# Recommendation tower on one core: ten selected tables, another order of steps, and one-input compares for the one-hots

**Profile.** The page is one execution under the profiler, slowest core; times in us unless marked ns, Lnnn a source line. Parts: engine busy times, 40 slices in busy tenths (PEclk is TensorE's granted clock), DMA queues, the critical chain, the costliest instruction groups (busy, mean ns, idle before and its releaser), DMA issues.

```text
span 150.4 us, 3690 instructions
## 1 busy us (share of the span) xinstructions
PE 111.4 (74%) x1608; PEld 96.9 (64%) x1608; DVE 77.3 (51%) x146; ACT 65.1 (43%) x112; POOL 73.5 (49%) x72
## 2 busy tenths in 40 slices
PE   5814993196393399959989799989974389658694
PEld 5703781174372378749978689889964279347592
DVE  0069912790972999899970997390000800006200
ACT  4266089706808934950734343543151114510131
POOL 4777778777877762785676297792000000000000
PEclk9996599569779659986999999999997869999869
DMA  1899984454651757911022001200000000000000
GB/s 20 202 385 351 342 327 146 92 182 131 208 171 55 184 188 179 371 40 57 21 53 57 17 22 39 57 17 17 0 4 4 0 4 0 0 4 4 0 0 1
DMA packets 6401, 14.87 MB, mean 99 GB/s; under 512 B 2417, under 2 KB 2929, under 8 KB 6386
## 3 DMA queue, kind: packets, MB, share of 16 engines
q1 hardware_dynamic: 4338, 10.45, 21.4%
q0 software_dynamic: 2048, 4.20, 9.9%
HBM read 14.64 MB, written 0.00 MB: 97 GB/s over the span
## 4 chain that ended last, share of the span: by engine, by line
PE 58%; ACT 15%; issue 11%; DVE 9%; DMA 5%; SPq 0%; DVEq 0%; ACTq 0%
PE picked L577 15%; PE picked L581 14%; PE mlp L633 10%; PE gram L607 8%; PE mlp L643 5%; ACT hi L378 5%; DMA ids_all<-in_ids_rows 4%; DVE square L536 4%; ACT embT L389 3%; ACT onehot_act L415 3%; DVE onehot L497 3%; PE rowsT L592 2%; PE mlp L623 1%; ACT embT L399 1%; DMA ids_sb<-in_ids 1%
## 5 line engine op out<-in xcount | busy, mean ns | idle before, releaser
L364 POOL DMA_INDIRECT rows_sb<-in_tbl,ids_sb x64 | 72.7, 1136 | 28.4 <-issue 18.3
L577 PE MATMUL picked<-onehot,hi 128*128 128x256 f32 (+1 forms) x120 | 42.4, 377 | 19.1 <-issue 16.1
L497 DVE TENSOR_TENSOR onehot<-ids_all,number_i 128x512 fp32r<-128x512 int32 x78 | 48.6, 691 | 7.6 <-DMA ids_all<-in_ids_rows 7.6
L581 PE MATMUL picked<-onehot,lo 128*128 128x256 f32 (+1 forms) x120 | 40.6, 361 | 3.2 <-DVE lo L482 3.2
L577 PEld LDWEIGHTS picked<-onehot,hi 128*128 128x128 f32 x120 | 26.6, 221 | 23.1 <-issue 17.4
L581 PEld LDWEIGHTS picked<-onehot,lo 128*128 128x128 f32 x120 | 26.6, 222 | 5.7 <-DVE lo L482 3.5
L482 DVE TENSOR_TENSOR lo<-raw,hi 128x1024 fp32r<-128x1024 f32 (+2 forms) x12 | 14.0, 1200 | 15.6 <-ACT hi L378 15.6
L415 ACT ACTIVATE onehot_act<-ids_all,minus 128x256 fp32r<-128x256 int32 (+1 forms) x22 | 12.5, 598 | 17.8 <-PE picked L581 16.6
L607 PE MATMUL gram<-embT 128*32 128x27 f32 x1024 | 12.2, 199 | 6.7 <-issue 6.5
L633 PE MATMUL mlp<-featsT,w_sb 128*128 128x128 f32 x96 | 15.3, 328 | 1.6 <-ACT featsT L456 1.6
L607 PEld LDWEIGHTS gram<-embT 128*32 128x32 f32 x1024 | 10.8, 114 | 8.5 <-issue 7.8
(11 more groups left out here) (31 smaller groups left out, 81.0 us busy)
## 6 DMA issues: line engine op xcount, KB each, us to landing
raw<-in_tbl SPq DMA_DIRECT2D x8, 512.0 KB, 3.7
raw<-in_tbl SPq DMA_DIRECT2D x3, 640.0 KB, 7.7
ids_all<-in_ids_rows SPq DMA_DIRECT2D x2, 768.0 KB, 5.4
rows_sb<-in_tbl,ids_sb POOLq DMA_INDIRECT x64, 3.4
ids_all<-in_ids_rows SPq DMA_DIRECT2D x2, 512.0 KB, 9.4
w_sb<-in_w SPq DMA_DIRECT2D x1, 768.0 KB, 5.7
w_sb<-in_w SPq DMA_DIRECT2D x1, 512.0 KB, 6.8
ids_all<-in_ids_rows SPq DMA_DIRECT2D x1, 256.0 KB, 5.8
```

Source lines behind the costliest of these rows:

```text
L364: pool.indirect_dma_start(rows_sb[:, n % ROWS_RING, x, :], None, tables[f], bass.IndirectOffsetOnAxis(ap=ids_sb[:, t, f:f + 1], axis=0),). ...
L497: dve.tensor_tensor(onehot[:, n % ONEHOT_RING, :].rearrange("p (x s) -> p x s", s=count), ids_all[:, at * PART:at * PART + count].unsqueez ...
L577: pe.matmul(picked[:, u % 2, at:at + count], hi[:, table_columns(k, c, c + 1)], ones[:, x * count:(x + 1) * count], start=(c == 0), stop=F ...
L581: final = pe.matmul(picked[:, u % 2, at:at + count], lo[:, table_columns(k, c, c + 1)], ones[:, x * count:(x + 1) * count], start=False, s ...
```

**Starting point.**

| | before |
|---|---|
| time, median of 3 runs (us) | 153.19 (151.25 to 154.05) |
| the profiled execution's own time (us) | 152.54 |
| its span in the trace (us) | 150.4 |
| mean granted TensorE clock | 0.875 |
| TensorE busy, of the span | 111.4 us, 74% |
| VectorE, ScalarE, GpSimd busy (us) | 77.3, 65.1, 73.5 |

**Computes.**

```python
e = jnp.stack([tbl_0[ids[:, 0]], ..., tbl_26[ids[:, 26]]], axis=1)     # 512 x 27 x 128
dot = jnp.einsum('bnd,bmd->bnm', e, e)
z = dot.reshape(512, 27 * 27)[:, idx]                                  # the 351 pairs i < j
h = jnp.concatenate([z, dense_ctx], axis=1)                            # 512 x 367
h = jnp.maximum(h @ W_top1 + b_top1, 0.0)                              # 512 wide
h = jnp.maximum(h @ W_top2 + b_top2, 0.0)                              # 256 wide
y = h @ W_top3
```

**Modification.** Ten tables are selected instead of 11, four of them for all samples, and 17 are looked up, in five groups of 3 or 4 per tile; there are now 10 units, 7 of them early. The list of steps also holds when one-hots are made ("make") and tables are split ("split"); a unit is read right after its last product, a gram comes in four parts, and the steps of neighbouring tiles are interleaved. VectorE's one-hots use `tensor_scalar` with the chunk's number as a scalar per partition, one instruction for each chunk, and signal every second piece; ScalarE makes two pieces in each unit, with one Relu for both. Rings change, the first ids are loaded before the wait for `ids_sb`, and the ten filler products ahead of the last features are gone. The diff, without its plain renumberings:

```diff
--- before.py
+++ after.py
@@ -23,11 +23,11 @@
-NS = 11
+NS = 10
 SMALLEST = sorted(range(NF), key=lambda f: (ROWS[f], f))[:NS]
-FULL = 5
+FULL = 4
 SELECTED = SMALLEST[:2] + SMALLEST[8:] + SMALLEST[2:8]
@@ -50,14 +50,10 @@
...
-ACT_PIECES = [2 if len(tables) == 1 else 1 for tables, _, _ in UNITS]
-DVE_PIECES = [FIRST_PIECE[u] + p for u in range(NU) for p in range(len(UNIT_PIECES[u]) - ACT_PIECES[u])]
-FIRST_DVE = [FIRST_PIECE[u] - sum(ACT_PIECES[:u]) for u in range(NU + 1)]
-ACT_MADE = [FIRST_PIECE[u] + p for u in range(NU)
-            for p in range(len(UNIT_PIECES[u]) - ACT_PIECES[u], len(UNIT_PIECES[u]))]
-DISTANCES = [sum(BATCH // UNITS[u][2] * min(max(a - sum(ACT_PIECES[:u]), 0), ACT_PIECES[u]) for u in range(NU))
-             for a in range(len(ACT_MADE) + 1)]
-FIRST_ACT = [sum(ACT_PIECES[:u]) for u in range(NU + 1)]
+ACT_PIECES = 2
+DVE_PIECES = [FIRST_PIECE[u] + p for u in range(NU) for p in range(len(UNIT_PIECES[u]) - ACT_PIECES)]
+DISTANCES = [sum(ACT_PIECES * BATCH // count for *_, count in UNITS[:u]) for u in range(NU + 1)]
+FIRST_DVE = [FIRST_PIECE[u] - ACT_PIECES * u for u in range(NU + 1)]
@@ -65,8 +61,8 @@
...
 PER_BANK = 4
-LOOKUP_GROUPS = [list(range(g, min(g + PER_BANK, NL))) for g in range(0, NL, PER_BANK)]
-NG = len(LOOKUP_GROUPS)
+NG = -(-NL // PER_BANK)
+LOOKUP_GROUPS = [list(range(g * NL // NG, (g + 1) * NL // NG)) for g in range(NG)]
@@ -74,6 +70,7 @@
...
 HALF = GROUPS // 2
+PARTS = 4
@@ -116,28 +113,27 @@
...
 ONEHOT_RING = 8
-ACT_RING = 3
-RAW_RING = 3
-ROWS_RING = 7
+ACT_RING = 2
+RAW_RING = 4
+ROWS_RING = 6
 WARM_UP = 14
-KEEP_WARM = 10
 IDS_BLOCKS = 2 * FULL + (NS - FULL)
-IDS_PIECES = [(0, 2, 0, None), (2, 6, 2, None), (6, 10, 6, None), (10, IDS_BLOCKS, 10, None),
+IDS_PIECES = [(0, 2, 0, None), (2, 4, 2, None), (4, 2 * FULL, 4, None), (2 * FULL, IDS_BLOCKS, 2 * FULL, None),
               (0, NS - FULL, IDS_BLOCKS, (NS - FULL) // 2 - 1)]
...
     if k < FULL:
-        return (k + 1) // 2, 2 * k
+        return min(k, 2), 2 * k
     return (3, FULL + k) if first == 0 else (4, k - FULL)
-UNIT_LOOKUPS = [1, 0, 1, 1, 1, 1, 1, 1]
+UNIT_LOOKUPS = [1, 0, 1, 1, 1, 1, 2]
@@ -165,38 +161,78 @@
...
+    def gram(t, *parts):
+        order.extend(("gram", t, part) for part in parts)
+
+    def split_for(u):
+        order.extend(("split", k) for k in range(NS) if FIRST_UNIT[k] == u)
+
+    def make(u):
+        order.append(("make", u))
+
+    make(0)
+    split_for(0)
+    split_for(1)
+    make(1)
+    split_for(2)
     for u in range(EARLY_UNITS):
+        split_for(u + 3)
         select(u)
+        if u + 2 <= EARLY_UNITS:
+            make(u + 2)
         transpose(UNIT_LOOKUPS[u])
-    steps(0, ("gram", 0))
-    select(8, 0, 4)
-    steps(0, ("gram", 1), ("pack",))
-    select(8, 4)
+    a, b, c = range(EARLY_UNITS, NU)
+    gram(0, 0)
+    select(a, 0, 2)
+    gram(0, 1)
+    select(a, 2, 4)
+    gram(0, 2)
+    select(a, 4, 6)
+    make(b)
+    gram(0, 3)
+    steps(0, ("pack",))
+    select(a, 6)
     transpose()
+    select(b)
     steps(0, ("features",))
-    steps(1, ("gram", 0))
-    steps(0, ("layer1", 0))
-    steps(1, ("gram", 1), ("pack",))
-    steps(0, ("layer1", 1))
+    transpose(2)
+    steps(0, ("layer1", 0), ("layer1", 1))
+    gram(1, 0)
+    steps(0, ("layer2", 0))
+    gram(1, 1)
+    steps(0, ("layer2", 1))
     transpose()
-    steps(0, ("layer2", 0), ("layer2", 1))
-    select(9, 0, 4)
+    gram(1, 2)
     steps(0, ("layer3",))
-    select(9, 4)
+    make(c)
+    gram(1, 3)
+    steps(1, ("pack",))
+    transpose()
+    select(c)
+    transpose(len(lookups) - NG)
     steps(1, ("features",))
+    gram(2, 0)
+    steps(1, ("layer1", 0))
+    gram(2, 1)
+    steps(1, ("layer1", 1))
+    gram(2, 2)
     transpose()
-    steps(1, ("layer1", 0), ("layer1", 1))
-    select(10, 0, 4)
-    steps(1, ("layer2", 0), ("layer2", 1))
-    select(10, 4)
+    steps(1, ("layer2", 0))
+    gram(2, 3)
+    steps(2, ("pack",))
+    steps(1, ("layer2", 1))
+    transpose()
     steps(1, ("layer3",))
-    transpose(2)
-    steps(2, ("gram", 0), ("gram", 1), ("pack",))
-    transpose()
-    steps(2, ("features",), ("layer1", 0), ("layer1", 1))
+    transpose(len(lookups))
+    gram(3, 0)
+    steps(2, ("features",))
+    gram(3, 1)
+    steps(2, ("layer1", 0))
+    gram(3, 2)
+    steps(2, ("layer1", 1))
+    gram(3, 3)
+    steps(3, ("pack",))
     steps(2, ("layer2", 0), ("layer2", 1), ("layer3",))
-    transpose(len(lookups))
-    steps(3, ("gram", 0), ("gram", 1), ("pack",), ("warm",))
     steps(3, ("features",), ("layer1", 0), ("layer1", 1), ("layer2", 0), ("layer2", 1), ("layer3",))
...
@@ -321,9 +357,9 @@
...
             sp.dma_start(ids_sb[:, :, :], ids).then_inc(ids_in, 16)
+            load_ids(0)
             sp.wait_ge(ids_in, 16)
             load_table(0)
-            load_ids(0)
             load_table(1)
@@ -403,45 +439,42 @@
...
                 tables, first, count = UNITS[u]
+                r = u % ACT_RING
                 act.wait_ge(ids_all_in[ids_at(tables[-1], first)[0]], 16)
-                for p in range(len(UNIT_PIECES[u]) - ACT_PIECES[u], len(UNIT_PIECES[u])):
-                    k, c = UNIT_PIECES[u][p]
+                if u >= ACT_RING:
+                    act.wait_ge(piece_used, FIRST_PIECE[u - ACT_RING + 1])
+                for p in range(ACT_PIECES):
+                    k, c = UNIT_PIECES[u][p - ACT_PIECES]
                     size = SIZES.index(CHUNKS[k])
                     _, at = ids_at(k, first)
-                    a = FIRST_ACT[u] + p - (len(UNIT_PIECES[u]) - ACT_PIECES[u])
-                    if a >= ACT_RING:
-                        act.wait_ge(piece_used, ACT_MADE[a - ACT_RING] + 1)
                     for x in range(BATCH // count):
-                        act.activation(onehot_act[:, a % ACT_RING, x * count:(x + 1) * count],
+                        column = p * BATCH + x * count
+                        act.activation(onehot_act[:, r, column:column + count],
                                        ids_all[:, at * PART:at * PART + count], ACT.Abs,
                                        bias=minus[:, size, c + x:c + x + 1]).then_inc(distance_done, 1)
-                    act.wait_ge(distance_done, DISTANCES[a + 1])
-                    act.activation(onehot_act[:, a % ACT_RING, :], onehot_act[:, a % ACT_RING, :], ACT.Relu,
-                                   bias=1.0, scale=-1.0).then_inc(onehot_act_done, 1)
+                act.wait_ge(distance_done, DISTANCES[u + 1])
+                act.activation(onehot_act[:, r, :], onehot_act[:, r, :], ACT.Relu,
+                               bias=1.0, scale=-1.0).then_inc(onehot_act_done, 1)
...
             act.wait_ge(negated, len(SIZES))
-            split_hi(0)
-            onehots_act(0)
-            split_hi(1)
             for step in SCHEDULE:
-                if step[0] == "select":
+                if step[0] == "split":
+                    split_hi(step[1])
+                elif step[0] == "make":
+                    onehots_act(step[1])
+                elif step[0] == "select":
                     _, u, first, last = step
                     if last == len(UNIT_PIECES[u]):
-                        if u + 1 < NU:
-                            onehots_act(u + 1)
-                        for k in range(2, NS):
-                            if FIRST_UNIT[k] == u + 2:
-                                split_hi(k)
                         read_selected(u)
...
                 elif step[0] == "gram":
-                    _, t, half = step
-                    if half == 0:
+                    _, t, part = step
+                    if part == 1:
                         act.wait_ge(gram_full, 2 * t + 1)
@@ -486,18 +519,20 @@
...
                 dve.wait_ge(ids_all_in[ids_at(tables[-1], first)[0]], 16)
-                for p in range(len(UNIT_PIECES[u]) - ACT_PIECES[u]):
+                for p in range(0, len(UNIT_PIECES[u]) - ACT_PIECES, 2):
                     k, c = UNIT_PIECES[u][p]
...
                     n = FIRST_DVE[u] + p
-                    x = BATCH // count
+                    x = 2 * BATCH // count
                     if n >= ONEHOT_RING:
-                        dve.wait_ge(piece_used, DVE_PIECES[n - ONEHOT_RING] + 1)
-                    dve.tensor_tensor(onehot[:, n % ONEHOT_RING, :].rearrange("p (x s) -> p x s", s=count),
-                                      ids_all[:, at * PART:at * PART + count].unsqueeze(1).broadcast_to([P, x, count]),
-                                      number_i[:, size, c:c + x].unsqueeze(2).broadcast_to([P, x, count]),
-                                      ALU.is_equal).then_inc(onehot_done, 1)
+                        dve.wait_ge(piece_used, DVE_PIECES[n + 1 - ONEHOT_RING] + 1)
+                    r = n % ONEHOT_RING
+                    columns = onehot[:, r:r + 2, :].rearrange("p r (x s) -> p (r x) s", s=count)
+                    for y in range(x):
```

(49 more changed lines are left out.)

**Effect.** Change in run time: -17.1%.

The changed kernel takes 126.37 us (median of four, 125.14 to 126.61) against 152.38 us (median of four, too; 153.19 ahead is of three); the ratio is 0.829, 95% interval 0.821 to 0.837. The profiled execution took 126.61 us, its span is 124.6.

The account below looks back on a forecast made before the run. It took TensorE as the bound, not full up to about 60 us through waits on ScalarE, nearly full from about 70 us until two serial tails. Sum: 153.2 - 10 - 5 - 3 - 4 + 6 = 137 us, range 131 to 147.

Parts of the forecast that it names:

- the order, taken at 5 + 3 + 4 us: Early units, start and tail: earlier reads and one-hots win 5 us, earlier ids and compare 3, quartered grams 4.
- ScalarE's late reading of finished units: Early units, 20 to 50 us: TensorE's missing 12.86 us are waits on ScalarE, which reads finished units late.
- The start, taken at 3 us: Before the first products: ids asked for before the first wait and a compare with one tensor input take 3 us off.
- The tail, taken at 4 us: Serial chain of tile 2: grams interleaved in quarters put it, with its 1.87 us transpose, under other products, 4 us.
- The dropped table, taken at 10 us: TensorE's early units: twenty 512-column products fewer, at about 0.53 us each, 10 us.
- run beside: Dropped table's price: four more transposes and four more gathers of 1.136 us run beside the other work.
- The allowance of 6 us for new waits: Set against the gains: ScalarE makes two pieces in every unit, gathers and compares may disturb each other; 6 us.
- The way to the other side: VectorE and GpSimd: compares and gathers exclude each other, run end to end; 151 us, up to 157; one chance in ten.
- Their speed matters little by itself: VectorE's compares, 48.6 us before, bound only half-batch units and would fit under TensorE even at the old cost.

**Why the prediction was right in its direction and wrong in its size.**

**The main cause.** The new order of steps is the gain. With it alone (11 tables, two-input compare, the early load of ids and the rings that go with it) the kernel took 124.0 us against 152.4 us, 28.4 us less. About half of that is one wait of VectorE's one-hots: taking it out of the old kernel by one exchange of two steps took 13.4 us off. The dropped table and the one-input compare together, put on top of the order as the change has them, end at 126.4 us, 2.4 us more. The four kernels with the new order, in us (those with 11 tables have three raw buffers, those with 10 have four):

| | two-input compare | one-input compare |
|---|---|---|
| 11 tables | 124.0 (122.7 to 125.1) | 122.1 (119.1 to 123.1) |
| 10 tables | 121.6 (121.1 to 122.2) | 126.4 (125.1 to 126.6) |

**The step that failed: the order, taken at 5 + 3 + 4 us** (5 for units that are read and one-hots that are made earlier, 3 for the start, 4 for the tail). In the trace of the order alone the start is 4.4 us shorter, the stretch from there to the first gram 14.6 us (48.6 against 63.2), and the tail 10.5. The prediction saw 12.86 us of idle TensorE between 20 and 50 us and gave 5 of them to the order, since it took the waits for ScalarE's late reading of finished units. That wait was misread: the chain of waits has ScalarE's rows in front of each gap (before unit 2 a read that ends at 28.2 us, the first product at 29.4), but what TensorE waited for was VectorE's order. The one-hots of a unit queued behind the low part of the table after it, and that waited for ScalarE's high part. Exchanging those two steps in the old kernel, and nothing else, took 13.4 us off (139.0 us), with ScalarE's late reads as they were. The remedy was among those that the prediction named: the new list leaves the one-hots behind a low part, but makes both a unit earlier, and with the order alone VectorE has no pause from 20 to 50 us. Its worth was set too low. An earlier high part on ScalarE, the other way to end that wait, was not tried by itself.

**The start, taken at 3 us,** was worth 5.1 us in the changed kernel (the first product with a low part at 8.35 us, not 13.45).

**The tail, taken at 4 us** for grams interleaved in quarters, was worth more, and the changed kernel doesn't get all of it. With the order alone the stretch from the first gram to the end is 63.2 us (57.7 to 120.9), against 73.7 before: 10.5 us. In the changed kernel it is 71.3 us, as the last gathers come too late; without 15 of the last tile's 17 gathers it is 65.2. Which of the steps in the tail gives the 10.5 us (the quartered grams, the interleaved tiles, the filler products left out) is not shown.

**The dropped table, taken at 10 us.** In the old order it gave 3 to 10 us (146.2 us, runs from 142.6 to 149.0). In the new order it gave 2.4 us with the two-input compare and cost 4.3 us with the one-input compare. The prediction priced twenty products at 0.53 us, a mean of durations that overlap, many of them at the lower clock (0.82 granted from 20 to 50 us); without gaps, at the full clock, they follow each other at 0.23 us, 4.6 us for the unit. Of these the first gram moved by 1.0 us (54.3 to 53.3 us), since without the unit TensorE stands 5.74 us before the next one: its one-hots again stand behind a low part that waits, here for the load of its table. The exchange was not tried in the new order. And the prediction let four more gathers "run beside", while they are at the end of the chain: with 11 tables and the one-input compare the last gather starts at 93.5 us, with ten at 97.5.

**The allowance of 6 us for new waits** (ScalarE's two pieces in each unit; gathers and compares that disturb each other) has no one counterpart. With the two-input compare back the changed kernel took 121.6 us, so the one-input compare cost 4.8 us; what ScalarE's two pieces cost is not shown. That 6 us comes near to the 6.4 us that 15 of the last tile's gathers cost (120.0 us without them) is luck: the sum has no term for gathers at the end of the chain.

**The way to the other side** (compares and gathers exclude each other and run end to end, 151 us or more) is there in a small measure. With the two-input compare back the mean gather fell from 1103 to 1050 ns, and the last transposes started at 97.2 us and not 100.0. The wait itself (4.15 against 1.64 us) is about half of the 4.8 us. The rest lies behind it, 24.6 against 22.0 us from the last transposes to the end, where the granted clock was lower: 0.74 from 97 to 110 us, against 1.00. The length of the wait alone does not settle the clock: in the kernel with 11 tables and the one-input compare the granted clock of the same window was 0.64, behind a wait of 1.86 us.

**"Their speed matters little by itself"**, said of VectorE's compares, does not hold. With 11 tables and the two-input compare VectorE was busy in all of the 30 us from 20 to 50, and the faster compare brought the first gram from 57.7 to 54.3 us; what that is worth in the kernel's time is not clear (124.0 to 122.1 us, with ranges that overlap). With ten tables VectorE had room and the early units waited for a table load, the first gram stayed (52.8 and 53.3 us), and only the price in gathers was left, 4.8 us. The dropped table and the faster compare both relieve the early units, and each makes the gathers end later: the last one starts at 91.5 us with neither, at 93.5 with the faster compare, at 94.6 with the dropped table and at 97.5 with both. The dropped table helps alone, the faster compare perhaps, and both together cost more than they bring.

**What to carry to other kernels.**

When an engine has a gap, look at what the instruction behind the gap reads, and follow that engine's own queue: here one-hots stood behind a step that a later unit needs, and one exchange was worth 9% of the time. An engine whose rows end last before the gap need not be the one that is waited for. Price a step by its spacing at the pace that the new stage will have, and ask which engine becomes the end once the first limit is gone; an engine that "runs beside", as the gathers did, can be the next limit after 20 us are won. Here two remedies for the same limit didn't add up, but their side costs did.

**What the runs showed of the hardware.**

A gather can stay on GpSimd far longer than usual while VectorE works without a pause. In the ten-table kernel in the old order one took 19.35 us, from 47.15 to 66.5 us, and VectorE's row of two-input instructions ended at 65.7 us; most of its other gathers took 0.94 us. It isn't always so: in the changed kernel VectorE ran from 35.8 to 54.6 us without a pause, with 52 one-input compares, and the gathers that began beside it from 37 us on took 0.95 us each, while one at 77.18 us took 3.72 us beside a row of 12 compares that began at 76.86. With the two-input compare put back the gather at that place took 3.47 us beside six compares, so the long ones do not come with the one-input compare alone. What decides it was not tried. The Trainium skill (SBUF — State Buffer, "Who interferes with whom") has a one-input VectorE instruction that uses both its ports, and a GpSimd instruction, block each other; it has one with two SBUF inputs contend with a GpSimd instruction that reads SBUF, but infers that `tensor_tensor` leaves a gather's descriptors alone. The first agrees with the longer mean gather, 1103 against 1050 ns, and not with the gathers of 0.95 us; the inference does not agree with the 19.35 us.

The one-input compare gains much at 512 elements and little at 256: eight of 512 took 3.25 us in a row, against 5.03 us for eight two-input ones. Forty of 256, which make 20 pieces, took 12.65 us in a row in the changed kernel, against 12.51 us for 20 two-input compares of 512 in the kernel with the order alone; twelve of 256 took 3.22 us, against 3.68 us for six two-input ones. The single durations (482 ns for 512 one-input elements, 378 for 256, 695 for 512 two-input) overlap in a row, so two of 378 ns do not add up to the time of a piece. The Trainium skill (VectorE: DVE Perf Modes, "The perf-mode tier table") gives fp32 `tensor_scalar` twice the rate of `tensor_tensor` at 2048 elements; at these sizes the rows show 0.65 of the time for 512, and between 0.87 and 1.01 for two halves.
